# Two attentions and two expert layers in fp32: other PSUM rings and 1024-wide maxima in the second attention, q and k rows filled to 64, an earlier copy of the sums in the first

### Which function is being tuned?

```python
def _L0_attn_a_ref(x, Wq, Wk, Wv, Wo, E):         # B, T, D = 8, 1024, 256; H = 16 heads, G = 4 kv heads, hd = 16
    q = (x @ Wq.T).reshape(B, T, H, hd).transpose(0, 2, 1, 3)
    ...                                           # k and v likewise with G heads, each repeated 4 times
    q = q * (1.0 / hd) ** 0.5
    scores = jnp.einsum('bhqd,bhkd->bhqk', q, k)
    dist = jnp.clip(pos[None, :] - pos[:, None], -MAX_POS + 1, MAX_POS - 1) + MAX_POS - 1      # MAX_POS = 128
    scores = scores + jnp.einsum('bhqd,kqd->bhqk', q, E[dist])
    attn = jax.nn.softmax(scores, axis=-1)
    out = jnp.einsum('bhqk,bhkd->bhqd', attn, v)
    return out.transpose(0, 2, 1, 3).reshape(B, T, D) @ Wo.T

def _L0_attn_b_ref(x, wq, bq, wk, bk, wv, bv, wo, bo):   # 16 heads of 16 for q, k and v, with biases
    scores = jnp.einsum('bhqd,bhkd->bhqk', q, k) * scale
    attn = jax.nn.softmax(scores, axis=-1)
    ...

def _L0_ffn_ref(x, w_router, w_gate, w_up, w_down):      # 32 experts, top 1, capacity 320
    ...

x = x + _L0_attn_a_ref(_layernorm(x), ...)
x = x + _L0_ffn_ref(_layernorm(x), ...)
x = x + _L0_attn_b_ref(_layernorm(x), ...)
x = x + _L0_ffn_ref(_layernorm(x), ...)
```

### Which lines change?

Attention B alone: pE goes from four banks to three and pM from three to four; the two 512-wide maxima of a head and a block of 128 queries become one `reduce_max` over two neighbouring banks that writes the negated maximum straight into nm; mpart and the joining reduction are gone; the max semaphores count pairs. Both attentions: the maxima's rows move from 48 and 49 to 62 and 63, rows 48 to 61 of q hold zeros and those of k ones, and the matmuls take 62 or 64 rows instead of 48 or 50; q's rows 32 to 63 and 96 to 127 are set once, before the loop. Attention A alone: on ACT, the copy of a unit's sums stands one window earlier, behind the second exp instead of the first.

```diff
--- before.py
+++ after.py
@@ -429,7 +429,8 @@
 WIN = KT
 WINDOWS = UNITS * WIN
 K2 = 3 * HD
-K2M = K2 + 2
+KZ = 62
+K2M = KZ + 2
 NREL2 = NREL - 1
 HEADS = (0, 2, 1, 3)
 LEAD_MAX = 13
@@ -437,8 +438,6 @@
 LEAD_TURN = 5
 BANDS = 3
 BIASES = 8
-RING = 4
-MAXRING = 3
 
 
 def windows(stages):
@@ -522,6 +521,9 @@
         names, rings = names + " far_max tail_ready band_ready", dict(rings, rel_out=4, bias_in=BIASES)
     s, give_back = semaphores(nc, names, **rings)
     NV = 1 if A else HG
+
+
+    RING, MAXRING, PARTS = (4, 3, 2) if A else (3, 4, 1)
     at_ring = ring_places(A)
     with ExitStack() as ctx:
         def sb(name, shape, dt=F32):
@@ -538,8 +540,8 @@
         nm = sb("nm", [P, 2, HG * 4])
         ms = sb("ms", [P, 2, HG * 4], F32R)
         mT = sb("mT", [2 * HG * 4, P], F32R)
-        mpart = sb("mpart", [P, 2, HG * 4, 3 if A else 2])
         if A:
+            mpart = sb("mpart", [P, 2, HG * 4, 3])
             rel = sb("rel", [P, NREL2], F32R)
             relsb = sb("relsb", [P, 4, 2, REL])
             bias = sb("bias", [P, BIASES, 2, 3 * P])
@@ -552,8 +554,9 @@
         with nc.Block() as block:
             @block.vector
             def _(dve):
-                nc.vector.memset(ks[32:64, :, :, :].bitcast(F32), 1.0)
-                nc.vector.memset(ks[96:128, :, :, :].bitcast(F32), 1.0)
+                for half in (32, 96):
+                    nc.vector.memset(ks[half:half + 32, :, :, :].bitcast(F32), 1.0)
+                    nc.vector.memset(qs[half:half + 32, :, :, :].bitcast(F32), 0.0)
 
         def place(g):
             u, w = divmod(g, WIN)
@@ -572,7 +575,7 @@
 
         def reduced(u, h, qb):
 
-            return 4 * (WIN * u + 4 * (h // 2) + qb) + 4 - 2 * (h % 2)
+            return PARTS * (2 * (WIN * u + 4 * (h // 2) + qb) + 2 - h % 2)
 
         with nc.Block() as block:
             @block.sync
@@ -635,7 +638,7 @@
                     sp.wait_ge(s["md_out"], 16 * (u + 1))
                     src = MD.rearrange("b (s a p r) q -> b p s a r q", s=2, a=2, p=2)
                     for p in range(2):
-                        row = 64 * p + K2
+                        row = 64 * p + KZ
                         sp.dma_start(qs[row:row + 2, u % BODY, :, :].bitcast(F32).rearrange("s a (r q) -> s a r q", q=P),
                                      src[u % BODY, p]).then_inc(s["m_in"][u % BODY], 16)
 
@@ -701,15 +704,18 @@
                     def step(g):
                         u, w, (_, _, qh) = place(g)
                         h, qb, row = 2 * (w // 4) + odd, w % 4, 64 * odd
-                        at = reduced(u, h, qb) - 2 + half
-                        out = pM[:, at % MAXRING, :]
+                        bank = 2 * reduced(u, h, qb) // PARTS - 2 + half
+                        out = pM[:, bank % MAXRING, :]
                         if w == 0 and odd and half == 0:
                             pe.wait_ge(s["qs_in"][u % BODY], 96 * (u // BODY + 1))
                             if u % 2 == 0:
                                 pe.wait_ge(s["ks_in"][(u // 2) % 3], 96 * (u // 6 + 1))
-                        wait(pe, s["max_free"], at - MAXRING + 1)
-                        query = qs[row:row + K2, u % BODY, h // 2, qb * P:(qb + 1) * P]
-                        keys = ks[row:row + K2, (u // 2) % 3]
+                        if A:
+                            wait(pe, s["max_free"], bank - MAXRING + 1)
+                        elif half == 0:
+                            wait(pe, s["max_free"], (bank - MAXRING) // 2 + 1)
+                        query = qs[row:row + KZ, u % BODY, h // 2, qb * P:(qb + 1) * P]
+                        keys = ks[row:row + KZ, (u // 2) % 3]
                         if not A:
                             last = nc.tensor.matmul(out, query, keys[:, h // 2, half * HALF:(half + 1) * HALF],
                                                     start=True, stop=True)
@@ -725,7 +731,8 @@
                                 if c // 4 == half:
                                     last = nc.tensor.matmul(out[:, (c % 4) * P:(c % 4 + m) * P], query,
                                                             keys[:, v, first * P:(first + m) * P], start=True, stop=True)
-                        last.then_inc(s["max_full"], 1)
+                        if A or half == 1:
+                            last.then_inc(s["max_full"], 1)
                     return step
 
                 def relative(g):
@@ -781,14 +788,16 @@
                     for odd in (1, 0):
                         h = 2 * (w // 4) + odd
                         at = h * 4 + qb
-                        first, second = (pM[:, (reduced(u, h, qb) - 2 + half) % MAXRING, :] for half in range(2))
-
+                        bank = 2 * reduced(u, h, qb) // PARTS - 2
+                        first, second = (pM[:, (bank + half) % MAXRING, :] for half in range(2))
+                        if not A:
+                            both = pM[:, bank % MAXRING:bank % MAXRING + 2, :].rearrange("p a k -> p (a k)")
+                            dve.wait_ge(s["max_full"], reduced(u, h, qb))
+                            nc.vector.reduce_max(nm[:, u % 2, at:at + 1], both, AX.X, negate=True).then_inc(s["max_free"], 1)
+                            continue
                         dve.wait_ge(s["max_full"], reduced(u, h, qb) - 1)
                         nc.vector.reduce_max(mpart[:, u % 2, at, 0:1], first, AX.X).then_inc(s["max_free"], 1)
                         dve.wait_ge(s["max_full"], reduced(u, h, qb))
-                        if not A:
-                            nc.vector.reduce_max(mpart[:, u % 2, at, 1:2], second, AX.X).then_inc(s["max_free"], 1)
-                            continue
                         blocks = window(4 * qh + qb)
                         far, lo = (KT - len(blocks)) * P - HALF, (blocks[0] + 1) * P
                         r = relative_of(u, h, qb)
@@ -799,12 +808,14 @@
                                                        scale=1.0, scalar=-3.0e38, op0=ALU.add, op1=ALU.max,
                                                        accum_out=mpart[:, u % 2, at, 2:3]).then_inc(s["max_free"], 1)
                     if w % 4 == 3:
-                        dve.wait_ge(s["max_free"], 4 * (g + 1))
-                        of = slice(2 * (w - 3), 2 * (w + 1))
-                        nc.vector.reduce_max(nm[:, u % 2, of], mpart[:, u % 2, of, :], AX.X,
-                                             negate=True).then_inc(s["nm_ready"], 1)
+                        dve.wait_ge(s["max_free"], 2 * PARTS * (g + 1))
+                        if A:
+                            of = slice(2 * (w - 3), 2 * (w + 1))
+                            nc.vector.reduce_max(nm[:, u % 2, of], mpart[:, u % 2, of, :], AX.X,
+                                                 negate=True).then_inc(s["nm_ready"], 1)
                     if w == WIN - 1:
-                        dve.wait_ge(s["nm_ready"], 2 * (u + 1))
+                        if A:
+                            dve.wait_ge(s["nm_ready"], 2 * (u + 1))
                         if u > 0:
                             dve.wait_ge(s["pe_free"], at_ring["t", u - 1] + 1)
                         nc.vector.tensor_copy(ms[:, 0, :], nm[:, u % 2, :]).then_inc(s["ms_hi"], 1)
@@ -870,7 +881,9 @@
                     nc.scalar.copy(osb[:, u % 2, :], pO[:, :]).then_inc(s["ot_copied"], 1)
 
                 windows(([(LEAD_REL, 1, copy_relative)] if A else [])
-                        + [(0, 1, exp(0)), (-WIN - 1, WIN, copy_out), (0, 1, exp(1)), (0, 1, exp(2)), (0, 1, exp(3)), (LEAD_TURN, WIN, copy_max)])
+                        + [(0, 1, exp(0))] + ([] if A else [(-WIN - 1, WIN, copy_out)]) + [(0, 1, exp(1))]
+                        + ([(-WIN, WIN, copy_out)] if A else [])
+                        + [(0, 1, exp(2)), (0, 1, exp(3)), (LEAD_TURN, WIN, copy_max)])
     give_back()
```

### What does the profiler show before the change?

How to read it: one execution, slowest core, us unless ns; L and a number is a source line. 1 busy time by engine, 2 the same in 40 slices (tenths; PEclk the granted TensorE clock), 3 DMA queues, 4 the chain that set the end, 5 groups by cost and what they waited for, 6 DMA issues and landing times. The chain is left out here.

```text
span 5236.7 us, 80162 instructions
## 1 busy us (share of the span) xinstructions
PE 4495.4 (86%) x26090; PEld 2392.0 (46%) x26090; DVE 3615.4 (69%) x8541; ACT 2743.5 (52%) x5260; POOL 1498.7 (29%) x1726
## 2 busy tenths in 40 slices
PE   7589999999999999956697869999999999855792
PEld 4345555555555555535465533333333333344561
DVE  5477776777776776738323868999999999678122
ACT  2257776676676776630111217777777777701110
POOL 3344444444444444406301830000000000057004
PEclk8779998999998998977798979999999999976896
DMA  6687887888777787634353752222222222132455
GB/s 204 193 262 241 244 243 224 245 242 243 230 242 226 236 252 236 209 85 157 116 177 117 274 185 49 56 52 56 56 55 57 57 57 57 27 122 71 154 178 156
DMA packets 580291, 830.34 MB, mean 159 GB/s; under 512 B 65399, under 2 KB 464751, under 8 KB 579928
## 3 DMA queue, kind: packets, MB, share of 16 engines
q1 hardware_dynamic: 567640, 793.03, 50.8%
q0 software_dynamic: 12288, 32.80, 2.0%
HBM read 466.57 MB, written 359.68 MB: 158 GB/s over the span
## 5 line engine op out<-in xcount | busy, mean ns | idle before, releaser
L849 ACT ACTIVATE Aa_probs<-Aa_pE 128x512 f32<-128x512 f32 x2048 | 1127.6, 602 | 601.0 <-PE Aa_pE L694 481.8
L849 ACT ACTIVATE Ba_probs<-Ba_pE 128x512 f32<-128x512 f32 x2048 | 1065.2, 605 | 284.6 <-PE Ba_pE L671 284.0
L787 DVE TENSOR_REDUCE Aa_mpart<-Aa_pM 128x1 f32<-128x512 f32 x1024 | 705.6, 689 | 538.3 <-PE Aa_pM L726 529.4
L726 PE MATMUL Aa_pM<-Aa_ks,Aa_qs 48*128 48x512 f32 (+3 forms) x2688 | 871.5, 415 | 6.3 <-DMA Aa_ks<-ka_parts 2.6
L714 PE MATMUL Ba_pM<-Ba_ks,Ba_qs 48*128 48x512 f32 x2048 | 761.0, 455 | 111.5 <-DMA Ba_ks<-kb_parts 34.0
L787 DVE TENSOR_REDUCE Ba_mpart<-Ba_pM 128x1 f32<-128x512 f32 x1024 | 701.8, 685 | 124.5 <-PE Ba_pM L714 121.7
L790 DVE TENSOR_REDUCE Ba_mpart<-Ba_pM 128x1 f32<-128x512 f32 x1024 | 696.7, 680 | 0.0
L679 PE MATMUL Aa_pE<-Aa_qs,Aa_ks 50*128 50x512 f32 (+3 forms) x2048 | 678.2, 397 | 2.9 <-DMA Aa_qs<-maxima 2.9
L751 PE MATMUL Aa_pO<-Aa_probs,Aa_vals 128*32 128x512 f32 x4096 | 586.7, 646 | 75.4 <-ACT Aa_osb L870 42.7
L671 PE MATMUL Ba_pE<-Ba_qs,Ba_ks 50*128 50x512 f32 x2048 | 613.6, 420 | 0.0
L679 PEld LDWEIGHTS Aa_pE<-Aa_qs,Aa_ks 50*128 50x128 f32 x2048 | 357.5, 197 | 539.5 <-ACT Aa_probs L849 470.7
(11 more groups left out here) (247 smaller groups left out, 5308.7 us busy)
## 6 DMA issues: line engine op xcount, KB each, us to landing
Aa_bias<-relative_rows SPq DMA_DIRECT2D x512, 384.0 KB, 5.3
relative_rows<-Aa_relsb SPq DMA_DIRECT2D x512, 382.0 KB, 4.4
Aa_qs<-q_parts SPq DMA_DIRECT2D x384, 64.0 KB, 3.0
Aa_ks<-ka_parts SPq DMA_DIRECT2D x192, 128.0 KB, 5.4
Ba_qs<-q_parts SPq DMA_DIRECT2D x384, 64.0 KB, 2.3
Ba_ks<-kb_parts SPq DMA_DIRECT2D x192, 128.0 KB, 4.3
q_parts<-Ap_parts SPq DMA_DIRECT2D x32, 512.0 KB, 2.8
vb<-Bp_vs SPq DMA_DIRECT2D x32, 512.0 KB, 3.9
```

The source lines that it names most:

```text
L726: last = nc.tensor.matmul(out[:, (c % 4) * P:(c % 4 + m) * P], query, keys[:, v, first * P:(first + m) * P], start=True, stop=True)
L787: nc.vector.reduce_max(mpart[:, u % 2, at, 0:1], first, AX.X).then_inc(s["max_free"], 1)
L849: nc.scalar.activation(probs[:, g % 2, HEADS[n], :], pE[:, at_ring["s", g, n] % RING, :], ACT.Exp).then_inc(s["pe_free"], 1)
```

### How fast was the old version?

| what | before |
|---|---|
| time, median of 3 runs | 5261.52 us (5242.74 to 5307.24) |
| the profiled execution: its own time, its span | 5238.72 us, 5236.7 us |
| mean granted TensorE clock | 0.905 of full |
| PE busy | 4495.4 us (86%) |
| DVE busy | 3615.4 us (69%) |
| ACT busy | 2743.5 us (52%) |
| POOL busy | 1498.7 us (29%) |
| PE busy, PE clock at 600 to 1200 us (attention A) | 579.36 of 600 us, 0.95 |
| PE busy, PE clock at 3400 to 3700 us (attention B) | 283.29 of 300 us, 1.00 |

### What was predicted before the run?

It took PE as attention A's bound and, in attention B, a loop through DVE's first reduction and the fourth maximum. 5261 - 65 - 42 - 40 + 15 gave about 5130 us, 8 times in 10 between 5045 and 5215.

### Faster or slower?

The kernel now needs 4.6% less time.

| what | before | after |
|---|---|---|
| time, median (4 runs each, measured side by side) | 5262.48 us (5242.74 to 5307.24) | 5033.07 us (5019.7 to 5037.09) |
| ratio after to before | | 0.954, 95% interval 0.95 to 0.958 |
| the profiled execution's own time, its span | 5238.72 us, 5236.7 us | 5036.50 us, 5034.5 us |
| mean granted TensorE clock | 0.905 | 0.923 |
| PE busy | 4495.4 us (86%) | 4363.1 us (87%) |

The changed kernel is 4.6% faster by the ratio. The medians differ by 229 us, where 131 us (5261 to 5130 us) had been forecast. A ratio, here and in the experiments, compares only the faster executions of both kernels, since in some the granted clock is lower and the time longer.

The account below looks back on a forecast made before the run.

Parts of the forecast that it names:

- Second attention: Attention B: four pM banks end the loop setting the window, 2.73 to 2.60 us, about 65 us less over 512 windows.
- the wide reduction: Attention B, on DVE: a 1024-wide reduction takes 1.2 us, two of them below 2.5 us, so DVE fits the window.
- The feared pauses of PE: Attention B: third-pE-bank wait plus slow DVE reduction pauses PE each window, halving the clock in a third; 5330 us; slower: 0.05.
- First attention, the waits: Attention A: PE's about 32 waits of 1.3 us for ACT's copy of the sums go when copied earlier, 42 us.
- First attention, the clock: Attention A: the half-clock stretches behind those waits cost perhaps 1 us each on top, taken as 40 us.
- Filled rows: Matmuls with filled rows: the columns, and so a matmul's time, stay as they are; no gain or cost counted.
- The cost of setting q's rows: Setting q's rows once: up to 5 us each at the reductions' rate, about 15 us added in all.

### Why the time came out below the range

The prediction added up 65 us for the second attention, 42 for waits and 40 for the clock in the first, less 15 for setting rows: 5130 us, between 5045 and 5215. Measured were 5033 us.

**Main cause of the outcome.** Most of the gain, 153 us of the first attention, comes from the copy of the sums in its new place: before, PE waited 32 times 1.3 us for this copy, and 22 times the granted clock then stood at half for 4 to 34 us although PE was busy again. With nothing but the copy moved, the first attention's 63 units took 1782.1 us at a clock of 1.00, where they had taken 1935.5 us at 0.94; with the whole change they took 1782.3. The other part, 69 us, is a shorter window in the second attention, 2.61 in place of 2.73 us. The prediction had both parts, and priced the clock's share of the first at less than half.

**Second attention: right.** The prediction said that the wait of the fourth maximum for the bank of the first sets the window, that a fourth bank ends it, and that the fourth scores, waiting for the first exp in a ring of three, then give 2.60 us and 65 us less. The trace has 2.61 us and 69.3 us. With the banks changed and the maxima left 512 wide the window was 2.60 us, and 61 of the 64 units took 1288.0 us, against 1288.3 with the whole change and 1363.6 before. So the banks are the cause, and the wide reduction adds nothing that shows. It takes 1.22 us, and 1.2 us had been assumed. DVE's busy time in this attention fell from 1253.9 to 1170.0 us, but that did not lie on the path that sets the window. The feared pauses of PE, with the clock at half, did not come: this attention's clock is 1.00.

**First attention, the waits: mechanism right, size low.** The prediction counted 32 waits of 1.3 us, 42 us. Those are what the trace books under the copy. At about as many other unit borders PE stood for 0.9 us in front of the same weighted sum. The waits view puts this down to "issue", 23.8 us in 27 times. The prediction left it out, and it went away when the copy was moved. The waits view of PE in the kernel before, 400 to 2100 us, has both:

```profile
PE Aa_pO L751 <- ACT Aa_osb L870: 36.9, 28, 1.3
PE Aa_pO L751 <- issue: 23.8, 27, 0.9
```

In all PE stands 63.6 us less, not 42.

**First attention, the clock: the term that was mis-sized.** "The waits cost perhaps 1 us each on top; I take 40 us" was the step that failed. It measured 89.6 us, or 2.8 us for each of the 32 waits: PE's busy time fell by that much with the same matmuls. The prediction had two samples, one of 10 us at half clock and one of 3, and took them for a mean over 32 waits; 10 us at half speed alone cost up to 5 us of work. The rows before had a better number. At 600 to 1200 us the mean clock stood at 0.95 with PE busy for 579 of 600 us. What a full clock can give back is then at most about 5% of the attention, an estimate of 97 us from 1935 us. To put 40 us there was to forecast that over half of the loss would remain, for which nothing in the trace spoke: each stretch at half clock began right after a wait.

**Filled rows: half right.** "Filled rows leave the columns of a matmul, and so its time, as they are" holds for one matmul: in the second attention at full clock a pair of scores and maximum still takes 0.5 us, and a weight load 0.18 us with 48 as with 62 rows. The Trainium skill, "TensorE: Matmul & The Clock Gate", Part 2, says of the weight load that its time goes by the columns and that the row count does not matter; the trace agrees. But it did not follow that rows are worth nothing. With the waits left in, 62 in place of 48 rows made the first attention 75 us shorter (1935.5 to 1860.5 us), all of it by the clock. In the changed kernel this can't be seen, since the moved copy has already removed the waits: with 48 rows put back the kernel took 5030.7 us, and the changed one, measured at another time, 5033.07. The filled rows and the moved copy are two remedies for one loss, and their gains do not add.

**The cost of setting q's rows: right as busy time.** Two settings of 3.47 us stand before each attention, 14 us in all; 15 had been taken. What they cost the kernel is not shown: without them and with 48 rows it took 2 us less, within the spread. The start of the first attention lay at 345.1 us before and 362.4 us after, but also at 359.5 us in a run that had no such settings.

**The sum.** The profiled executions give -153 for A, -69 for B and +20 for the rest, -202 us. The medians give -229 us: the profiled execution of the kernel before, at a clock of 0.905, was 24 us below its own median, that of the changed kernel 3 us above. Against the forecast gain of 131 us, the clock term is 50 us too small and the waits 22 us; these two are most of the miss of 97 us. The time of the kernel before goes with its clock, 5225.17 us at 0.908 and 5302.1 us at 0.892 in two runs on one chip, and the changed kernel's hardly does (5019.7 to 5037.09 us).

**Still open.** All 22 falls followed waits of 1.3 us and none those of 0.9 us, but 10 of the 32 longer waits had no fall behind them. Why these had none, why one fall lasts 4 us and another 34, and why rows count that are only multiplied by zero, no run here tells.

### What carries over to other kernels?

Where PE is busy and its mean granted clock is below 1.00, look in short stretches for what stood in front of each fall of the clock, and price a short wait by the clock as well as by its own length: here 64 us of standing still cost 90 us more in slower matmuls. Bound that term by the mean clock of the stage, not by a sample or two. A copy that empties an accumulator belongs right behind the last matmul that fills it, at a point where its engine waits for PE anyway. And before an instruction is widened, look which bank's release the next step waits for: in the second attention the whole gain came from giving one bank from one ring to the other, and the wider instruction added nothing.

### What did the runs show of the hardware?

- After 22 of 32 waits of 1.3 us in an otherwise busy stream of matmuls the granted clock stood at 0.50 (1.2 GHz), for 4 to 34 us; behind one of them it stayed there through 10 us of unbroken PE work. After stops of 0.9 us in the same run it did not fall. The Trainium skill, "TensorE: Matmul & The Clock Gate", section "A second HAM failure mode: psum-queue depth-cycling", tells of frequent short idle times of PE between groups of matmuls that make the clock swing between its two levels. The trace agrees in the swings, 22 in one attention, though PE's idle times here are not frequent: about one in 30 us.
- The more rows the matmuls used, the less the clock fell, even though the added rows carry zeros on one side. At equal waits (about 75 us in all), equal columns and equal counts of matmuls, the first attention took 1935.5 us with 48 and 50 rows, 1886.0 us with 54 and 56, and 1860.5 us with 62 and 64; the clock was 0.94, 0.97 and 0.99. A second kernel with 62 and 64 rows and the same waits took 1860.7 us.
- The loss varies from execution to execution: in one with other banks in the second attention the first attention, unchanged, took 2034.5 us at a clock of 0.88, with the same waits of 42.5 us for the copy. The clock fell 28 times ahead of its last 40 us, for up to 40 us.
- One reduction over two PSUM banks, 1024 wide, took 1.22 us, and two of them in a row 2.36 us, against 0.69 us for one of 512.
